# Two chained attentions on 8 cores: query in plain f32, the second pair's score tiles spread over four banks, its maxima moved into the query stage

## The diff under test

- The query is made by plain f32 matmuls from `wq_sb` and `xT_sb`, one product and one bias matmul for each of the four parts r; the splitting of x, of wq and of the query's low-rank part is gone from ScalarE, VectorE and GpSimd. Its halves go to the banks ST[0] and PR[1].
- The second attention's maxima of the second pair are interleaved with the four parts of the query and the first two scores; the maxima of the first attention follow them.
- The second pair's scores of the first attention (`wide_scores0`) fill four banks at once. Those of the second attention (`wide_scores1`) come in two calls of four chunks each; odd chunks write to the other half of the 128 rows than even ones, so that each call has eight tiles (four row groups by two column halves). The values' matrix `v1b` has its halves exchanged for odd chunks of this pair.
- The order of all engines follows; VectorE also normalises the second attention's first pair ahead of the divisors of the first attention, and copies the first attention's values in four instructions, not eight.

```diff
-        low_x = sb("low_x", [P, TOKENS], F32R)
+        low_x = sb("low_x", [P, TOKENS])
...
-        bqh, bql = (o0h[:, i].rearrange("p r b q -> p (r b q)") for i in range(2))
-        boh, bol = (kb0h_first[:, i].rearrange("p g t -> p (g t)") for i in range(2))
-
-        wqh, wql = woh, wol
-        xh, xl = (sb(name, [P, KT, TOKENS], F32R)[:] for name in ("xh", "xl"))
+        boh, bol = (kb1h[:, 0, i] for i in range(2))
...
-        SN1_UNITS, SN0_UNITS = (0, 2 * NC), NC
+        SN1_UNITS, SN0_UNITS = (0, NC), 2 * NC
         ST1_UNITS, ST0_UNITS = (0, 2 * NC), NC
 
         OUT0 = [ST[1], SN[1], PV[0]]
+        Q0 = [ST[0], PR[1]]
+
+
+        WIDE0 = [ST[0], ST[1], SN[0], SN[1]]
+        WIDE1 = [[ST[0], SN[0]], [ST[1], SN[1]]]
+
+        def score_bank(unit):
+
+            if unit < ST0_UNITS + UNITS0:
+                return ST[unit % 2]
+            if unit < ST1_UNITS[1]:
+                return WIDE0[unit % 4]
+            return WIDE1[unit % 4 // 2][unit % 2]
 
...
-        def low_wq(engine, waits, half, done):
-
-            waits.wait_ge(ld_wq[half], 16)
-            waits.wait_ge(ac_wqh, half + 1)
-            engine.tensor_tensor(wql[:, 2 * half:2 * half + 2].rearrange("p r (k m) -> p k r m", k=KT),
-                                 wq_sb[:, :, 2 * half:2 * half + 2],
-                                 wqh[:, 2 * half:2 * half + 2].bitcast(F32).rearrange("p r (k m) -> p k r m", k=KT),
-                                 ALU.subtract).then_inc(done, 1)
...
-            def project_q0(half):
-
-                pe.wait_ge(ac_wqh, half + 1)
-                if half == 0:
-                    pe.wait_ge(dv_v0, 8)
-                    pe.wait_ge(ac_xh, 1)
-                    pe.wait_ge(po_xl, 1)
-                    pe.wait_ge(dv_bias, 1)
+            def project_q0(r):
+
+                if r == 0:
                     pe.wait_ge(ac_low, 2)
-                bank = PR[half]
-                parts = [(2 * half + i, bank[:, i * TOKENS:(i + 1) * TOKENS]) for i in range(2)]
-                for r, o in parts:
-                    for k in range(KT):
-                        mm(o, wqh[:, r, k * P:(k + 1) * P], xh[:, k, :], start=(r % 2 == 0 and k == 0), stop=False)
-                        mm(o, wqh[:, r, k * P:(k + 1) * P], xl[:, k, :], start=False, stop=False)
-                pe.wait_ge(dv_wql, half + 1)
-                for r, o in parts:
-                    for k in range(KT):
-                        mm(o, wql[:, r, k * P:(k + 1) * P], xh[:, k, :], start=False, stop=False)
-                pe.wait_ge(dv_low, 1)
-                pe.wait_ge(dv_bl, 1)
-                for r, o in parts:
-                    mm(o, bqh[:, r * P:(r + 1) * P], low_x[:], start=False, stop=False)
-                    last = mm(o, bql[:, r * P:(r + 1) * P], low_x[:], start=False, stop=(r % 2 == 1))
-                last.then_inc(pe_q0, 1)
+                    pe.wait_ge(ld_bq, 16)
+                if r % 2 == 0:
+                    pe.wait_ge(ld_wq[r // 2], 16)
+                o = Q0[r // 2][:, r % 2 * TOKENS:(r % 2 + 1) * TOKENS]
+                for k in range(KT):
+                    mm(o, wq_sb[:, k, r, :], xT_sb[:, k, :], start=(r % 2 == 0 and k == 0), stop=False)
+                last = mm(o, bq_sb[:, r * P:(r + 1) * P], low_x[:], start=False, stop=(r % 2 == 1))
+                if r % 2:
+                    last.then_inc(pe_q0, 1)
 
...
+            def wide_scores1(four):
+
+                unit = ST1_UNITS[1] + 4 * four
+                if four == 0:
+                    pe.wait_ge(ac_mt, 2)
+                    pe.wait_ge(dv_fold, 2)
+                    pe.wait_ge(dv_k1, 2)
+                pe.wait_ge(po_qm1, 2 + four + 1)
+                pe.wait_ge(ac_ex, unit)
+                tiles = [(n, half, odd, slice((2 * n + half) * QD, (2 * n + half + 1) * QD),
+                          slice((half ^ odd) * CH, ((half ^ odd) + 1) * CH))
+                         for odd in range(2) for n in range(2) for half in range(2)]
+                for i in range(2):
+                    for n, half, odd, rows, cols in tiles:
+                        c = 4 * four + 2 * i + odd
+                        mm(WIDE1[n][odd][cols, i * 256:(i + 1) * 256],
+                           k1[rows, 1, c * CH:(c + 1) * CH], qm1[rows, 1, c].rearrange("p h q -> p (h q)"),
+                           start=(i == 0), stop=False)
+                for i in range(2):
+                    for n, half, odd, rows, cols in tiles:
+                        c = 4 * four + 2 * i + odd
+                        last = mm(WIDE1[n][odd][cols, i * 256:(i + 1) * 256],
+                                  fold1[rows, 1, c, :], mT1[rows, 1, :], start=False, stop=(i == 1))
+                last.then_inc(pe_st, 4)
+
+            def wide_values1(four, i):
+
+                unit = ST1_UNITS[1] + 4 * four
+                if i == 0:
+                    pe.wait_ge(ac_v1, 8)
+                    pe.wait_ge(dv_n1, 2 * four + 2)
+                else:
+                    pe.wait_ge(ac_ex, unit + 4)
+                for n in range(2):
+                    for odd in range(2):
+                        c = 4 * four + 2 * i + odd
+                        bank = next(piece[2] for piece in PIECES1[1][::-1] if c >= piece[0])
+                        pe.wait_ge(ac_ex, unit + 2 * n + odd + 1)
+                        for h in range(4):
+                            last = mm(bank[h * QD:(h + 1) * QD, (n * 4 + c % 4) * CH:(n * 4 + c % 4 + 1) * CH],
+                                      v1b[:, 1, c, n, h, :],
+                                      pT[(unit + 2 * n + odd) % RING][:, (i * 4 + h) * CH:(i * 4 + h + 1) * CH], **ONE_MM)
+                last.then_inc(pe_pv, 2)
+
...
+            def wide_scores0():
+
+                unit = ST0_UNITS + UNITS0
+                pe.wait_ge(ac_mt, 4)
+                pe.wait_ge(ac_ex, unit)
+                pe.wait_ge(dv_mx, SN1_UNITS[1] + NC)
+                tiles = [(i, slice(i * QD, (i + 1) * QD)) for i in range(UNITS0)]
+                for b in range(2):
+                    for i, rows in tiles:
+                        mm(WIDE0[i][:, b * 256:(b + 1) * 256], kb0[rows, 2 + b].rearrange("p g t -> p (g t)"),
+                           q0[rows, 2 + b].rearrange("p r q -> p (r q)"), start=(b == 0), stop=False)
+                for i, rows in tiles:
+                    mm(WIDE0[i][:], pick0_sb[rows], mT0[rows, 1, :], start=False, stop=True).then_inc(pe_st, 1)
+
...
             low_rank(1, ST[1][:, TOKENS:2 * TOKENS], xT_sb)
+            pe.wait_ge(ac_v1, 4)
             project_q0(0)
+            maxima1(1, 0)
+            maxima1(1, 1)
+            project_q0(1)
             turn_maxima1(0, ST[1])
-            pe.wait_ge(ac_v1, 4)
-            project_v1(1, ST[0])
+            maxima1(1, 2)
+            maxima1(1, 3)
+            pe.wait_ge(dv_v0, 4)
+            project_v1(1, PR[0])
             pe.wait_ge(ac_kb0, 2)
-            project_q0(1)
-
-            pe.wait_ge(ac_v1, 8)
+            project_q0(2)
+            maxima1(1, 4)
+            maxima1(1, 5)
+            project_q0(3)
+            pe.wait_ge(dv_q0, 1)
             scores1(0, 0)
+            maxima1(1, 6)
+            maxima1(1, 7)
+            scores1(0, 1)
             maxima0(0, 0)
             maxima0(0, 1)
-            scores1(0, 1)
             values1(0, 0)
+            scores1(0, 2)
             maxima0(0, 2)
             maxima0(0, 3)
-            scores1(0, 2)
             values1(0, 1)
+            scores1(0, 3)
+            pe.wait_ge(ac_v1, 8)
+            turn_maxima1(1, PR[0])
             maxima0(1, 0)
             maxima0(1, 1)
-            scores1(0, 3)
             values1(0, 2)
+            pe.wait_ge(ac_mt, 2)
+            turn_maxima0(0)
             maxima0(1, 2)
             maxima0(1, 3)
-            turn_maxima0(0)
-            maxima1(1, 0)
-            maxima1(1, 1)
+            values1(0, 3)
             scores0(0, 0)
-            values1(0, 3)
-            maxima1(1, 2)
-            maxima1(1, 3)
+            turn_maxima0(1)
             scores0(0, 1)
-            turn_maxima0(1)
-            maxima1(1, 4)
-            maxima1(1, 5)
             values0(0, 0)
-            maxima1(1, 6)
-            maxima1(1, 7)
-            scores0(1, 0)
+            wide_scores0()
             values0(0, 1)
-            scores0(1, 1)
-            pe.wait_ge(dv_mx, SN1_UNITS[1] + NC)
-            turn_maxima1(1, SN[1])
-
-            scores1(1, 0)
+            wide_scores1(0)
             values0(1, 0)
-            scores1(1, 1)
             values0(1, 1)
-            values1(1, 0)
-            scores1(1, 2)
+            wide_scores1(1)
+            wide_values1(0, 0)
+            wide_values1(0, 1)
+            low_rank_out()
+            wide_values1(1, 0)
             outputs1(0, 0)
             outputs1(0, 1)
-            values1(1, 1)
-            scores1(1, 3)
-            low_rank_out()
-            values1(1, 2)
-            values1(1, 3)
```

(159 more changed lines are left out.)

## The computation

```python
def _lora_linear(x, W, A, B): return x @ W + 2.0 * (x @ A @ B)

# first attention: x, ctx (32, 64, 512); 32 query heads on 8 key heads of 16
q = _lora_linear(x, Wq, Aq, Bq);  k = _lora_linear(ctx, Wk, Ak, Bk);  v = _lora_linear(ctx, Wv, Av, Bv)
attn = softmax(einsum('bhqd,bhtd->bhqt', q, k) / 4)
x = x + _lora_linear(attn @ v, Wo, Ao, Bo)

# second attention: q, k, v all from ctx, channels are the 64 rows of a batch, time its 512 columns
# in 8 chunks of 64; 8 heads of 8
qh, kh, vh = proj(ctx, Wq, bq), proj(ctx, Wk, bk), proj(ctx, Wv, bv)
scores = einsum('bnqhd,bnkhd->bnhqk', qh, kh) / sqrt(8) + where(mask > 0, 0, -1e9)
out = (softmax(scores) @ vh) @ W_out.T + b_out
out = out.T * masks + x
return (out - mean(out)) * rsqrt(var(out) + 1e-5)
```

## The kernel as it stood

| | us |
|---|---|
| time, median of 2 | 92.52 |
| time of the profiled execution | 91.74 |
| its span on the slowest core (core 5, granted clock 0.951) | 89.9 |
| spans of the other seven | 84.9 to 86.9 (clock 0.954 to 0.970) |

### Profiler output for the unedited kernel

How to read it: one execution, slowest core, us unless ns; L and a number is a source line. 1 busy time by engine, 2 the same in 40 slices (tenths; PEclk the granted TensorE clock), 3 DMA queues, 4 the chain that set the end, 5 groups by cost and what they waited for, 6 DMA issues and landing times.

```text
span 89.9 us, 2213 instructions; the slowest of 8 cores (84.9 to 89.9 us)
## 1 busy us (share of the span) xinstructions
PE 76.5 (85%) x902; PEld 55.2 (61%) x902; DVE 57.6 (64%) x106; ACT 42.5 (47%) x83; POOL 44.9 (50%) x65
## 2 busy tenths in 40 slices
PE   5999998999919999982799899999499999999600
PEld 5925584689519999460566466674145778869500
DVE  0235359443689998438005897563999989999650
ACT  2320984707093089617274635704646279223330
POOL 7899409790089966902400294008805005774930
PEclk9999999999985899999659999999999999999995
DMA  2979999998920000000000000000000000000005
GB/s 23 238 188 325 288 335 224 396 368 248 251 67 0 0 0 0 7 0 4 0 7 0 4 0 7 0 0 0 0 7 0 0 7 0 4 7 0 0 22 211
DMA packets 3994, 7.28 MB, mean 81 GB/s; under 512 B 392, under 2 KB 2316, under 8 KB 3856
## 3 DMA queue, kind: packets, MB, share of 16 engines
q1 hardware_dynamic: 3824, 7.00, 25.8%
q10 hardware_dynamic: 160, 0.14, 0.5%
HBM read 6.62 MB, written 0.52 MB: 79 GB/s over the span
## 4 chain that ended last, share of the span: by engine, by line
PE 63%; DVE 18%; ACT 7%; issue 6%; POOL 2%; POOLq 1%; DVEq 0%; ACTq 0%
PE st L528 9%; PE sn L644 4%; PE sn L474 4%; PE pr L388 4%; DVE wo_sb L1191 4%; PE st L572 4%; PE pv L556 4%; PE pr L442 3%; PE sn L478 3%; PE st L393 3%; PE pr L443 3%; ACT wq_sb L827 2%; PE sn L490 2%; PE pr L447 2%; PE st L534 2%
## 5 line engine op out<-in xcount | busy, mean ns | idle before, releaser
L1124 DVE TENSOR_REDUCE m<-sn 128x8 f32<-128x512 f32 x16 | 10.4, 682 | 7.3 <-PE sn L478 7.3
L528 PE MATMUL st<-qm,k 32*64 32x256 f32 x128 | 9.5, 413 | 4.2 <-ACT wq_sb L827 3.0
L827 ACT ACTIVATE p_more<-st 128x512 f32<-128x512 f32 x12 | 6.5, 595 | 10.0 <-PE st L534 5.4
L1132 DVE TENSOR_REDUCE m<-sn 128x8 f32<-128x512 f32 x8 | 5.2, 687 | 7.8 <-PE sn L490 7.8
L945 POOL TENSOR_TENSOR qm<-q,consts_sb 128x1024 f32<-128x1024 f32 x4 | 7.5, 1894 | 5.0 <-ACT q L755 5.0
L827 ACT ACTIVATE wq_sb<-st 128x512 f32<-128x512 f32 x12 | 6.5, 593 | 6.0 <-PE st L575 3.1
L528 PEld LDWEIGHTS st<-qm,k 32*64 32x64 f32 x128 | 4.5, 137 | 7.4 <-issue 3.1
L474 PE MATMUL sn<-kb1h,qm1h 128*128 128x256 f32 x32 | 8.3, 341 | 0.8 <-DVE m L1132 0.4
L442 PE MATMUL pr<-xh,woh 128*128 128x256 f32 x16 | 5.4, 357 | 2.2 <-DVE v0b L1155 2.2
L474 PEld LDWEIGHTS sn<-kb1h,qm1h 128*128 128x128 f32 x32 | 5.0, 193 | 2.8 <-DVE m L1124 1.7
L995 POOL TENSOR_TENSOR o0l<-o,o0h 128x512 fp32r<-128x512 f32 x2 | 2.6, 1276 | 8.3 <-ACT o0h L842 8.3
(11 more groups left out here) (200 smaller groups left out, 202.2 us busy)
## 6 DMA issues: line engine op xcount, KB each, us to landing
wq_sb<-in_wq SPq DMA_DIRECT2D x2, 512.0 KB, 11.4
wo_sb<-in_wo SPq DMA_DIRECT2D x1, 1024.0 KB, 14.1
cn_sb<-in_cn SPq DMA_DIRECT2D x2, 256.0 KB, 6.0
cT_sb<-in_cT SPq DMA_DIRECT2D x1, 512.0 KB, 8.3
wkv_sb<-in_wkv SPq DMA_DIRECT2D x1, 512.0 KB, 9.3
xT_sb<-in_xT SPq DMA_DIRECT2D x1, 512.0 KB, 9.7
lora_b_sb<-in_lora_b SPq DMA_DIRECT2D x2, 256.0 KB, 11.3
xn_sb<-in_xn SPq DMA_DIRECT2D x2, 256.0 KB, 11.3
```

Of the source, the lines that this page charges most:

```text
L528: mm(ST[n][half * CH:(half + 1) * CH, odd * 256:(odd + 1) * 256], k1[rows, j, c * CH:(c + 1) * CH], qm1[rows, j, c].rearrange("p h q -> p ...
L827: f(pT[unit % RING], ST[unit % 2][:], ACT.Exp, scale=scale).then_inc(ac_ex, 1)
L1124: v.tensor_reduce(m1[:, j, c].rearrange("p h b -> p (h b)"), SN[unit % 2][:].rearrange("p (m t) -> p m t", t=CH), AX_X, ALU.max).then_inc( ...
L1132: v.tensor_reduce(m0[:, j, u * NKV:(u + 1) * NKV], SN[unit % 2][:].rearrange("p (m t) -> p m t", t=S), AX_X, ALU.max).then_inc(dv_mx, 1)
```

## Measured

The kernel now needs 6.1% less time.

The kernel after takes 87.67 us (median of 11), beside 92.41 of the kernel before (median of 10); these medians are of all executions, and the ratio, 0.9387 with the interval 0.9296 to 0.9478, is of the fast ones alone, in which no die ran longer than the other at a lower clock. The profiled execution took 85.24 us.

What follows compares the result with a forecast made beforehand. TensorE, busy 85% of the span, was taken as the bound. Query +2, maxima -6.5, wide scores -2.5, banks +1.2, new waits +0.8: -5, so 87.5 us, from 84.5 to 91.0; faster by over 2% 0.80.

Steps and rivals of the forecast that it cites:

- the largest term: Second pair's maxima leave their place at 53 to 60 us, with VectorE's part and the wait behind its reciprocal: -6.5 us.
- the term for the wide scores: Second pair's scores, 8 us in six steps: twice as many tiles at once and fewer ScalarE exchanges, -2.5 us.
- The query stage: Plain products take 8.7 us, not 6.7, start 1.5 earlier, eight maxima add 3.7; first scores at about 38, not 36.10: +2.
- the wait behind the reciprocal: VectorE's reciprocal of 1.75 us stood ahead of the first moved maxima; its wait goes, within the -6.5 us.
- the banks: Four banks must be free at once, so exponentials of 0.6 us stand unhidden before each wide call: +1.2 us.
- New waits: Waits between the engines that the change adds: 0.8 us.
- The way to the other side: Half clock spreads over the longer query and four-bank exchanges stall TensorE 2 us each: 93.5 us; slower had chance 0.08.

## Afterwards

### Why the prediction was right, and which terms were not

**The forecast was 87.5 us; the measurement is 87.67, beside 92.41 before.** The number came out, in part by luck: the largest term, 6.5 us for the moved maxima, was earned mostly by two things that the prediction did not have, and the term for the wide scores was far too small for the time.

**The main cause.** From its first maxima to the second pair's reciprocal a core with the usual start needed 60.6 us before and needs 55.6 after where it stays at full clock, 5.0 less. It loses 2.5 us up to the first scores and gains 7.5 behind them: 2.3 from a wait for ScalarE that its new order removed, 1.5 from a stretch of lower clock that is gone, 2.3 from the moved maxima and the order that follows them, 1.4 from the wide scores. But the time is that of the slowest of eight cores, and there the wide scores decide. With the plain query alone the kernel took 93.7 us beside 91.7 before; with the maxima and ScalarE's order moved as well and the scores narrow, 93.3; with the wide scores and the new ScalarE order but the maxima in their old place, 90.3 beside 91.7; with all, 87.7. So without the wide scores the change gains nothing in the time, and with them 5.6 us more: the fastest execution with narrow scores took 91.3 us, the slowest of the kernel after 89.3. The maxima in their old place cost 2.6 us with wide scores, in an arrangement that adds a wait of 3.5 us of its own, and the plain query costs 2. In these sums kernels of different chips stand side by side, on which the kernel before had medians of 91.7, 91.7 and 92.4.

**The query stage (forecast: first scores 1.9 us later; measured 2.5).** The size was nearly right. Twenty plain products at 0.43 us stand where 56 split products were; of the eight maxima that the forecast put between them only six stand there. The forecast took its rows from a core that ran part of this stage at half clock; beside that core the way from the first maxima to the first scores is 1.4 us longer, beside one at full clock 2.5. Alone the plain query puts the first scores off by 1.3 us, from 32.03 to 33.35. That it frees 6 us of VectorE gained nothing: TensorE still waited 2.1 us there for VectorE's copies of the values.

**The maxima and the wait behind the reciprocal (forecast: -6.5 us behind the first scores, -7.0 with the wide scores, their banks and the new waits).** From the first scores to the second pair's reciprocal it takes 30.74 us after, at full clock, and took 38.25 before, 7.5 more. The size fits, the reasons only in part. The reciprocal of VectorE that stood in the chain cost TensorE almost nothing: it had scores and values to do meanwhile and stood idle for 0.14 us, from 49.61 to 49.75. What went instead was, first, the wait of 2.3 us from 37.0 to 39.3. ScalarE could make the high part of bo only when the first attention's maxima no longer needed its place, and the exponentials stood behind it; the change gives it another place and another turn. With this new order and the maxima put back where they were, the stage was as short as in the kernel after (11.9 us against 11.7, and 14.1 with the old order). No run changed this order alone, so that its share of the time is not shown. Second, 1.5 us were a stretch of lower clock, from 39.8 to 43.2 us, that seven of the eight cores had before; no core of the kernel after has it. Moving the maxima is the rest: from the kernel with the query alone to the one with narrow scores and moved maxima the way fell from 36.7 to 32.2 us, by 4.6, of which 2.3 are the wait for ScalarE. The maxima cost 1.3 us in the query stage again, so that a core at full clock keeps about 1 us of them.

**The wide scores (forecast: -2.5, and +1.2 for the banks, -1.3 together).** At full clock the sum was right and its parts were not: from the first attention's scores to the second pair's reciprocal it took 20.4 us with narrow scores and 19.0 with wide ones, 1.4 less. But the three wide calls take 4.0 us of TensorE where six narrow steps took about 8, so 4 us are saved there, and all but 1.4 of them go into waits and the new order. One call of the second attention's scores does 16 products and their masks in 1.4 us on eight tiles (on a core at full clock, from 60.08 to 61.44 us), where a narrow step takes 1.2 to 1.35 us for half of that. The Trainium skill, page "TensorEngine Tiling (Array Packing)", section "Tiling Modes", lists 32 by 64 as a form with eight tiles; by this trace they do run side by side. What failed is the step from there to the time. The prediction knew half clock only as a danger to the longer query. In fact many cores fall to half clock at about 50 us. With narrow scores they stay there until 66.8 us, which makes the way to the reciprocal 6.3 us longer (26.7 against 20.4); with wide scores they are back by 57, and it is 2.6 us (21.6 against 19.0). With only the first attention's scores wide the stretch was short too, and cores with it took 83.4 to 84.0 us: that one call is the part that shortens the stretch. That kernel took 90.7 us all the same, so the stretch is not the whole of the time.

**New waits (forecast 0.8 us).** They exist: ScalarE copies the first attention's high part, which waits for VectorE, ahead of four exponentials. With that copy behind them the second wide call came 1.1 us earlier and the quickest cores took 78.8 to 79.4 us, not 80.0. The time did not show it: 89.3 us (median of 4).

**The way to the other side (forecast 93.5 us).** The danger was half clock over the longer query, with stalls of 2 us at the four banks. It was named in the wrong place; the waits ahead of the second attention's two wide calls were 1.2 and 1.1 us. The kernel without the wide scores did take 93.3 us, by a half-clock stretch, in the second pair's stage and not in the query.

**What stays open.** The runs show that the stretch ends early with the wide call and late without it, at the same busy share of TensorE in its first 6 us (4.74 and 4.75 us of 6), and at the same place. Why the clock comes back earlier was not shown; nor why some cores of one execution have no stretch at all. The Trainium skill, page "TensorE: Matmul & The Clock Gate", section "HAM oscillation — how this bites in real kernels", tells of a kernel in which waits for data send TensorE back to its slow clock again and again. The traces bear out waits as a cause only in part: in the kernel before a wait of 2.3 us, from 37.0 to 39.3, stood ahead of the fall at 39.8, but cores of the kernel with the query alone had the same wait, from 38.3 to 40.6, and went on at full clock; and ahead of the fall at 50 us stood a wait of only 0.66 us, which other cores had without a fall.

### What to carry to other kernels

On several cores the time is the slowest core's, so a change has to be judged on two scales: a stage of a core at full clock, which shows what was saved, and how many cores lose how much to half-clock stretches, which can be larger (6.3 us here, where the wide scores save 1.4 at full clock). Read the granted clock in windows for a slow and a quick core of the same execution before you credit or blame a part of a change. Measure from a common step and not from the start of the span, as cores begin their first maxima 8.8 to 12.7 us into it. And price a wait by TensorE's own idle time: a reciprocal of 1.75 us stood in the chain and cost 0.14 us, while a copy that nobody had counted stood ahead of exponentials and cost 2.3.

### What the runs showed of the hardware

- The granted clock differs between cores that run the same program in the same execution: 80.0 us at 0.993 and 83.4 us at 0.943 after, 81.5 us at 0.984 and 88.3 us at 0.897 with narrow scores.
- At the same place in the program and with the same busy share (4.74 and 4.75 of 6 us at half clock) full clock came back at 56.9 us in the kernel after and at 66.8 us in the one with narrow scores. There TensorE was busy for 5.9 of the 6 us from 54 to 60 us and stayed at half clock.
- Single cores start late: their first projections take 3.39 to 3.73 us, not 1.93, and their first maxima begin at 11.65 to 12.68 us, not at 8.83 to 9.74. Such a core was the slowest in the profiled executions of the kernel before (89.9 us), of the kernel with only the first attention wide (88.9) and of the one with the high part behind the exponentials (87.5), in the last two with a half-clock stretch in the second pair's stage. The trace of the kernel after has no such core; in its other executions cores of 83.1 us at 0.99 and of 87.4 us at 0.92 look like them.
